# A gated recurrent cell beside attention and a mixture of experts: the product of the cell's state with the query is issued on GpSimd instead of VectorE

## The chip, the cores and the metric

The kernel runs on one core of one Trainium2 chip. The metric is the device time of one execution in microseconds (us); the median of three runs of the kernel before is 4725.95 us (4724.31 to 4727.84). In the rows, PE is TensorE, PEld its weight load, DVE is VectorE, ACT is ScalarE, POOL is GpSimd, SP is SyncE.

## What is computed

Two layers of a network on x of 32 x 256 x 128, float32. Each layer takes a layernorm of x and adds two branches to x. In the first layer the branches are a WKV time mixing and a mixture of 8 experts. In the second they are a recurrent cell and a block of causal attention with another mixture of 8 experts. The change lies in the cell. For each of 256 time steps, over 32 batch rows and 4 blocks, the cell keeps a 32 x 32 state S:

```python
retrieved = einsum('bnij,bnj->bni', S, kn)
outer     = (v - retrieved)[..., :, None] * kn[..., None, :]
S_upd     = tanh(beta[..., None] * S + outer)
S_new     = (1 - w) * S + w * S_upd
Sq        = einsum('bnij,bj->bni', S_new, q)
block_out = Sq * (Sq * sigmoid(Sq))
out       = einsum('bn,bnd->bd', softmax(logits), block_out)
```

Only `Sq` of the new state with the step's query is touched by the change. Nothing in the next step needs it; only the step's output does.

## The kernel before

The first layer and the second layer's inputs take the first part of the time (up to about 1400 us of the span). Then comes the loop of the second layer: `UNITS` = 16 units, each of 16 cell steps (`STEPS`, counted from 0) and, beside them, the attention and the experts of 2 batch rows (4 tiles of 128 tokens). The 128 partitions hold 4 blocks x 32 batch rows of the cell, and the state `St` is 128 x 1024 float32, the first slice of the buffer `SC`. The other slices of `SC` are `PRD`, `ZB`, `BS`, `TH` and `PQ`; the keys `KN`, values `VV`, queries `QQ` and decays `BT` of 16 steps lie in `HT`; `RET` is `NSC`. The profile calls them by these buffers.

Each engine has its own instruction stream, written by hand in the order in which it is issued, with semaphores between the engines. There is no scheduler.

One cell step on VectorE (`scan_step`) is: `PRD` = St x key (L780), `BS` = St x beta (L781), the row sums of `PRD` (L783), value minus these (L788), the outer product `ZB` (L791), `ZB += BS` in two halves (L795). ScalarE then takes the tanh of each half (L447) and scales it (L450). When a half of this is there, VectorE updates that half of the state (L803). Between these instructions, `beside_step` puts pieces of the attention and of the experts into slots 0 to 4: in steps 0 to 8 the maxima of the scores (L809, slots 1, 3 and 4; slot 1 and 3 of step s+1 and slot 4 of step s serve chunk s), in steps 12 to 15 the accumulation of the experts (L834).

`products(u, k)` (L761 to L764) forms `PQ` = St x query of step k: 128 x 1024 with the query broadcast over the rows. It is called in step k+1, after L795 and before slot 4, so before the state of step k is overwritten by L803 of step k+1; the last one of a unit, k = 15, comes after the last step, between two halves of the last expert's accumulation. It waits until TensorE has read the product before (`sq_summed`), for there is one `PQ`. TensorE's `sum_products` (L557) adds up the columns of `PQ` with 8 matmuls against the identity, at fixed places of its own order. VectorE reduces two steps' sums at a time (L769). L803 waits for `sq_product`, so that the state isn't overwritten while it is read.

TensorE's order in a unit: in steps 0 to 8 for each of 8 chunks the scores (L479 to L489), the transposes of the exponentials (L500), the products with the values (L512, L516) and, before the chunk's last transposes, `sum_products`; then the projections of the next unit's cell (L543), the router and, in steps 11 to 15, the experts' hidden layer and output (L566, L576) with a `sum_products` between them; at the end `sum_products` of steps 14 and 15 and the cell's output.

GpSimd does three short powers a unit: the norm of the keys (L325, 16 columns) and the reciprocal deviations of two layernorms (L232, 4 columns). Its whole loop is L323 to L330.

## Time and profile before

| | us |
|---|---|
| median of three runs | 4725.95 |
| span of the profiled execution (its own time, as the page gives it) | 4724.5 |
| PE busy | 3970.4 (84%) |
| DVE busy | 3490.1 (74%) |
| ACT busy | 2147.9 (45%) |
| POOL busy | 123.1 (3%), 85 instructions |
| L764, the product, on DVE | 312.7, 256 instructions |

Busy time is an average over stages. The loop of the second layer, from about 1404 us to 4660 us, has 16 units of some 201 to 210 us. Within a unit the engine that sets the pace changes, so a unit is to be read in stretches. The rows show the unit from 2424 us to 2629 us.

### The profile page before, as it was taken

What the parts mean: (1) busy time and instruction counts of PE and PEld (TensorE: products, weight loads), DVE (VectorE), ACT (ScalarE), POOL (GpSimd) and SP (SyncE); (2) the same over time, 40 slices, a digit from 0 to 9 for tenths busy, and PEclk for the clock granted to TensorE, in tenths of its full rate; (3) what the DMA queues carried; (4) which work ended last, traced back from release to release, by engine and by line L of the source; (5) the groups of instructions that cost most, each with busy time, mean ns of one, the idle gap of its engine ahead of it and who ended that gap; (6) DMA issues with size and microseconds to landing.
All of it is one profiled execution on the core that took longest, in us unless ns stands there. A gap on an engine that the chain in (4) does not pass through costs nothing.

```text
span 4724.5 us, 67499 instructions
## 1 busy us (share of the span) xinstructions
PE 3970.4 (84%) x23076; PEld 3095.3 (66%) x23076; DVE 3490.1 (74%) x6414; ACT 2147.9 (45%) x4922; POOL 123.1 (3%) x85
## 2 busy tenths in 40 slices
PE   4337999999989798887979879797988979888797
PEld 1115777777768576766867667586766757676675
DVE  8993222222238988888898898988889898898885
ACT  2222444444445454454545545454444545455452
POOL 0000000000000000000000000000000000000000
PEclk7668999999987887778777786877778777787777
DMA  2000000000000000000000000000000000000001
GB/s 64 0 0 18 0 0 0 0 0 0 0 18 1 1 1 1 1 1 1 1 1 1 1 2 1 1 1 1 1 1 1 1 1 1 1 1 1 1 1 36
DMA packets 13719, 20.08 MB, mean 4 GB/s; under 512 B 920, under 2 KB 10816, under 8 KB 12864
## 3 DMA queue, kind: packets, MB, share of 16 engines
q1 hardware_dynamic: 13376, 15.91, 1.1%
q8 instruction: 166, 2.72, 0.3%
q14 instruction: 177, 1.45, 0.1%
HBM read 11.72 MB, written 4.19 MB: 3 GB/s over the span
## 4 chain that ended last, share of the span: by engine, by line
issue 41%; PE 38%; DVE 18%; ACT 2%; POOL 2%; DVEq 0%; DMA 0%; POOLq 0%; SPq 0%; ACTq 0%
PE PB L557 10%; PE PB L489 6%; PE PB L516 6%; PE PB L500 5%; DVE NSC L783 3%; PE PB L512 3%; PE PB L482 3%; DVE SC L764 2%; DVE SC L803 2%; DVE SC L795 2%; PE PB L485 1%; DVE SC L780 1%; PE PB L576 1%; DVE RX L834 1%; POOL SM L325 1%
## 5 line engine op out<-in xcount | busy, mean ns | idle before, releaser
L557 PE MATMUL PB<-SC,CST 128*128 128x128 f32 x4096 | 750.2, 359 | 78.1 <-DVE SC L764 78.1
L557 PEld LDWEIGHTS PB<-SC,CST 128*128 128x128 f32 x4096 | 709.1, 268 | 135.6 <-issue 74.3
L1332 DVE SCALAR_TENSOR_TENSOR X<-PB,GATE,X 128x128 f32 (+1 forms) x512 | 144.2, 345 | 628.2 <-PE PB L1123 628.2
L1017 ACT ACTIVATE HT<-PB,CST 128x512 f32<-128x512 f32 x512 | 347.1, 689 | 498.9 <-PE PB L1088 497.2
L1123 PEld LDWEIGHTS PB<-W,HT 128*128 128x128 f32 x4096 | 478.9, 194 | 40.6 <-issue 38.3
L355 ACT ACTIVATE W<-PB,NM 128x128 f32<-128x128 f32 (+1 forms) x1024 | 418.0, 422 | 159.7 <-DVE NM L809 159.4
L365 ACT ACTIVATE W<-PB 128x512 f32<-128x512 f32 x384 | 229.9, 603 | 562.3 <-PE PB L516 328.9
L1123 PE MATMUL PB<-W,HT 128*128 128x128 f32 x4096 | 483.6, 278 | 0.0
L1088 PE MATMUL PB<-SC,W 128*128 128x512 f32 x1024 | 461.4, 596 | 0.0
L447 ACT ACTIVATE SC<-SC 128x512 f32<-128x512 f32 x512 | 301.3, 629 | 285.2 <-DVE SC L795 285.2
L576 PE MATMUL PB<-W,HT 128*128 128x128 f32 x2048 | 297.7, 307 | 113.0 <-DVE RX L834 98.5
L809 DVE TENSOR_REDUCE NM<-PB 128x2 f32<-128x512 f32 (+1 forms) x384 | 263.4, 686 | 170.3 <-PE PB L489 152.3
L576 PEld LDWEIGHTS PB<-W,HT 128*128 128x128 f32 x2048 | 282.2, 219 | 148.6 <-DVE RX L834 124.0
L516 PE MATMUL PB<-VT,W 128*128 128x8 f32 x2048 | 376.6, 293 | 0.0
L803 DVE SCALAR_TENSOR_TENSOR SC<-SC,SM 128x512 f32<-128x512 f32 x512 | 361.1, 749 | 11.1 <-ACT SC L450 10.0
L516 PEld LDWEIGHTS PB<-VT,W 128*128 128x128 f32 x2048 | 348.9, 241 | 0.0
L450 ACT ACTIVATE SC<-SC,SM 128x512 f32<-128x512 f32 x512 | 339.4, 713 | 0.0
L489 PE MATMUL PB<-W,QM 32*128 32x256 f32 x1024 | 335.6, 452 | 0.0
L795 DVE TENSOR_TENSOR SC<-SC 128x512 f32<-128x512 f32 x512 | 329.8, 687 | 0.6
L1088 PEld LDWEIGHTS PB<-SC,W 128*128 128x128 f32 x1024 | 188.0, 191 | 199.8 <-issue 199.8
L780 DVE TENSOR_TENSOR SC<-SC,HT 128x1024 f32<-128x1024 f32 x256 | 313.5, 1225 | 6.6
L764 DVE TENSOR_TENSOR SC<-SC,HT 128x1024 f32<-128x1024 f32 x256 | 312.7, 1222 | 6.4 <-PE PB L557 6.4
(261 smaller groups left out, 5900.9 us busy)
## 6 DMA issues: line engine op xcount, KB each, us to landing
W<-in_W SPq DMA_DIRECT2D x2, 2048.0 KB
out<-X SPq DMA_DIRECT2D x16, 256.0 KB, 2.3
W<-in_W1b SPq DMA_DIRECT2D x1, 1024.0 KB
W<-in_W2b SPq DMA_DIRECT2D x1, 1024.0 KB
X<-in_x SPq DMA_DIRECT2D x1, 512.0 KB, 4.6
WC<-in_WC SPq DMA_DIRECT2D x1, 264.0 KB
WA<-in_WA SPq DMA_DIRECT2D x1, 256.0 KB, 2.6
CST<-in_CST SPq DMA_DIRECT2D x1, 234.5 KB, 2.9
```

What stands on the lines that cost most here:

```text
L355: last = nc.scalar.activation(PEX[:, j, n * w:(n + 1) * w], PB[j][:, n * w:(n + 1) * w], ACT.Exp, bias=NM[:, j, n:n + 1], accum_out=RS[:, ...
L489: last = nc.tensor.matmul(PB[j][:, n * T:(n + 1) * T], QM[q0:q1, h, b * T + P:b * T + 2 * P], KT[q0:q1, b * T:b * T + T], start=False, sto ...
L516: last = nc.tensor.matmul(PB[5][:, P + o:P + o + HD], PTS[:, 1 + h // 2, col:col + P], VT[:, 2 * b + kt, o:o + HD], start=(kt == 0), stop= ...
L557: last = nc.tensor.matmul(PB[7][:, (k % 2) * P:(k % 2 + 1) * P].rearrange("p (i l) -> p i l", l=4), ident, pq[:, :, 4 * m:4 * m + 4], star ...
L576: last = nc.tensor.matmul(yb[:, i * P:(i + 1) * P], HT[:, e % 2, c * TOK + i * P:c * TOK + (i + 1) * P], W2[:, e * H1C + c, :], start=(c = ...
L764: V.tensor_tensor(v3(PQ), v3(St), bi(QQ[:, k, :]), ALU.mult).then_inc(sig["sq_product"], 1)
L780: m = ch.mark(V.tensor_tensor(v3(PRD), v3(St), bi(KN[:, st, :]), ALU.mult))
L795: V.tensor_tensor(rows(ZB, h), rows(ZB, h), rows(BS, h), ALU.add).then_inc(sig["z_ready"], 1)
L803: ch.updated = ch.mark(V.scalar_tensor_tensor(rows(St, h), rows(St, h), SM16[:, 6, st:st + 1], rows(TH, h), ALU.mult, ALU.add))
L1017: nc.scalar.activation(HT[:, e % 2, c * TOK:(c + 1) * TOK], PB[c][:, :], ACT.Relu, bias=CST[:, C_B1 + k:C_B1 + k + 1]).then_inc(sig["b_h"], 1)
L1088: nc.tensor.matmul(PB[c][:, :], W1[:, k * P:(k + 1) * P], XU, start=True, stop=True).then_inc(sig["b_hp"], 1)
L1123: last = nc.tensor.matmul(yb[:, i * P:(i + 1) * P], HT[:, e % 2, c * TOK + i * P:c * TOK + (i + 1) * P], W2[:, e * H0C + c, :], start=(c = ...
```

## The change

The product is taken out of VectorE's stream and put into GpSimd's. GpSimd issues it as soon as both halves of the state are updated (a new semaphore, `s_updated`, counted by L803 in place of VectorE's own chain) and TensorE has read the product before. VectorE waits on `s_updated` where it waited on its own chain. The 16 products of a unit stand behind the first two powers of GpSimd's loop; the third power (`h_rstd`) stands behind the product of step 9. The last product of a unit no longer splits the last expert's accumulation. `PER_CELL` only counts the chain's increments.

```diff
-PER_CELL = 167
+PER_CELL = 135
 CELL_SEMS = (
...
-    "z_ready", "th_done", ...
+    "s_updated", "z_ready", "th_done", ...
...
         def cell_pool(pool):
+            def products(u, k):
+
+                pool.wait_ge(sig["s_updated"], 2 * (u * STEPS + k) + 2)
+                pool.wait_ge(sig["sq_summed"], 1 + u * STEPS + k)
+                nc.gpsimd.tensor_tensor(v3(PQ), v3(St), bi(QQ[:, k, :]), ALU.mult).then_inc(sig["sq_product"], 1)
+
             with pool.Fori(0, UNITS) as u:
...
-                pool.wait_ge(sig["h_var"], u + 1)
-                rstd_pow(RSTD[:, :], VE[:, :], TILES, sig["h_rstd"])
+                pool.wait_ge(sig["vq_copied"], u + 1)
+                for k in range(STEPS):
+                    products(u, k)
+                    if k == 9:
+                        pool.wait_ge(sig["h_var"], u + 1)
+                        rstd_pow(RSTD[:, :], VE[:, :], TILES, sig["h_rstd"])
...
-            def products(u, k):
-
-                dve.wait_ge(sig["sq_summed"], 1 + u * STEPS + k)
-                V.tensor_tensor(v3(PQ), v3(St), bi(QQ[:, k, :]), ALU.mult).then_inc(sig["sq_product"], 1)
-
...
                 if st >= 1:
-                    ch.reach(ch.updated)
+                    dve.wait_ge(sig["s_updated"], 2 * (u * STEPS + st))
...
-                if st >= 1:
-                    products(u, st - 1)
                 beside(4)
                 if st >= 1:
                     dve.wait_ge(sig["sq_product"], u * STEPS + st)
                 for h in range(2):
                     dve.wait_ge(sig["w_ready"], 2 * (u * STEPS + st) + h + 1)
-                    ch.updated = ch.mark(V.scalar_tensor_tensor(rows(St, h), rows(St, h), SM16[:, 6, st:st + 1],
-                                                                rows(TH, h), ALU.mult, ALU.add))
+                    V.scalar_tensor_tensor(rows(St, h), rows(St, h), SM16[:, 6, st:st + 1],
+                                           rows(TH, h), ALU.mult, ALU.add).then_inc(sig["s_updated"], 1)
...
-                add_expert(u, E - 1, (0, 1))
-                ch.reach(ch.updated)
-                products(u, STEPS - 1)
-                add_expert(u, E - 1, (2, 3))
+                add_expert(u, E - 1, range(TILES))
```

What moves, on VectorE first: step 12 of a unit from the sum of `ZB` to the update of the state. Before:

```order
L795 TENSOR_TENSOR SC<-SC 128x512 [waits dve_chain]
L795 TENSOR_TENSOR SC<-SC 128x512
L763 REGISTER_ALU
L764 TENSOR_TENSOR SC<-SC,HT 128x1024 [waits sq_summed]
L829 REGISTER_ALU [waits h_gate]
L834 SCALAR_TENSOR_TENSOR RX<-PB,GATE,RX 128x128 [waits m_y]
L834 SCALAR_TENSOR_TENSOR RX<-PB,GATE,RX 128x128 x3
L802 ISA [waits sq_product]
L803 SCALAR_TENSOR_TENSOR SC<-SC,SM 128x512 [waits w_ready]
```

The same place in the changed kernel, and on into step 13 (its lines are 3 to 5 higher: L800 was L795, L837 was L834, L806 was L803, L785 was L780):

```order
L800 TENSOR_TENSOR SC<-SC 128x512 [waits dve_chain]
L800 TENSOR_TENSOR SC<-SC 128x512
L832 REGISTER_ALU [waits h_gate]
L837 SCALAR_TENSOR_TENSOR RX<-PB,GATE,RX 128x128 [waits m_y]
L837 SCALAR_TENSOR_TENSOR RX<-PB,GATE,RX 128x128 x3
L805 REGISTER_ALU [waits sq_product]
L806 SCALAR_TENSOR_TENSOR SC<-SC,SM 128x512 [waits w_ready]
L805 REGISTER_ALU
L806 SCALAR_TENSOR_TENSOR SC<-SC,SM 128x512 [waits w_ready]
L832 REGISTER_ALU
L837 SCALAR_TENSOR_TENSOR RX<-PB,GATE,RX 128x128 [waits m_acc,m_y]
L785 TENSOR_TENSOR SC<-SC,HT 128x1024 [waits s_updated]
```

L764 is gone between the sum and the expert's accumulation, and the next step's first product of the state waits on the new semaphore. Now the head of GpSimd's loop in the changed kernel, which before held only the powers:

```order
L331 TENSOR_TENSOR SM<-SM,CST 128x16 [waits p_ss]
L232 TENSOR_TENSOR RSTD<-VE,CST 128x4 [waits f_var]
L325 ISA [waits vq_copied]
L326 REGISTER_ALU [waits s_updated]
L327 TENSOR_TENSOR SC<-SC,HT 128x1024 [waits sq_summed]
L325 ISA
L326 REGISTER_ALU [waits s_updated]
L327 TENSOR_TENSOR SC<-SC,HT 128x1024 [waits sq_summed]
```

The multiplication of 128 x 1024 now stands there 16 times a unit, each behind the update of the state and behind TensorE's sum of the product before.

## Rows read from the trace of the kernel before

**Rows 1.** Windows: us, PE, PEld, DVE, ACT, POOL busy (count), PE clock, DMA, GB/s.
```profile
2463.00:2553.00 90.00, 89.31 (x496) 77.57 (x499) 72.29 (x96) 48.95 (x148) 0.00 (x0) 0.71 0.00 1
2553.00:2613.00 60.00, 48.84 (x370) 37.42 (x362) 59.66 (x109) 26.02 (x48) 1.41 (x1) 0.92 0.00 1
```

**Rows 2.** Group of L764 on VectorE: busy, mean ns | idle before.
```profile
L764 DVE TENSOR_TENSOR SC<-SC,HT 128x1024 f32<-128x1024 f32 x256 | 312.7, 1222 | 6.4 <-PE PB L557 6.4
```

**Rows 3.** Timeline of VectorE, step 12: start us, us, instruction.
```profile
2576.79 1.23 DVE L780 TENSOR_TENSOR SC<-SC,HT 128x1024 f32<-128x1024 f32 x1
2577.94 1.22 DVE L781 TENSOR_TENSOR SC<-SC,HT 128x1024 f32<-128x1024 f32 x1
2579.07 1.21 DVE L783 TENSOR_REDUCE NSC<-SC 128x32 f32<-128x1024 f32 x1
...
2581.80 1.29 DVE L795 TENSOR_TENSOR SC<-SC 128x512 f32<-128x512 f32 x2
2583.01 1.22 DVE L764 TENSOR_TENSOR SC<-SC,HT 128x1024 f32<-128x1024 f32 x1
...
2585.18 1.41 DVE L803 SCALAR_TENSOR_TENSOR SC<-SC,SM 128x512 f32<-128x512 f32 x2
```

**Rows 4.** Timeline of ScalarE, step 12: the scaling that L803 waits for.
```profile
2583.66 1.32 ACT L450 ACTIVATE SC<-SC,SM 128x512 f32<-128x512 f32 x2
```

**Rows 5.** Chain that ended last, step 1: start us, us, what.
```profile
2446.01 0.61 DVE NM L809
...
2447.72 1.12 PE PB L500 x4
```

**Rows 6.** Chain that ended last, end of the unit.
```profile
2613.71 3.68 PE PB L576 x16
2617.39 1.80 PE PB L557 x16
2619.21 1.24 DVE SC L764
```

**Rows 7.** Group of POOL's 4-column powers, 16 units and 16 before them.
```profile
L232 POOL TENSOR_TENSOR RSTD<-VE,CST 128x4 f32<-128x4 f32 x48 | 54.9, 1144 | 3079.7 <-DVE VE L222 3079.7
```

**Rows 8.** Timeline of POOL: L973 and the three powers of one unit.
```profile
371.64 5.43 POOL L973 TENSOR_TENSOR W<-W,NSC 128x32 f32<-128x32 f32 x1 [62.01 <-DVE W L1296]
...
2426.18 2.90 POOL L325 TENSOR_TENSOR SM<-SM,CST 128x16 f32<-128x16 f32 x1 [68.91 <-DVE SM L691]
2429.04 1.01 POOL L232 TENSOR_TENSOR RSTD<-VE,CST 128x4 f32<-128x4 f32 x1
2561.01 1.41 POOL L232 TENSOR_TENSOR RSTD<-VE,CST 128x4 f32<-128x4 f32 x1 [130.97 <-DVE VE L222]
```

**Rows 9.** Timeline of VectorE beside the first and the last of these powers.
```profile
2427.92 0.42 DVE L712 TENSOR_TENSOR CMP<-CMP,CST 128x256 f32<-128x256 f32 x1
...
2560.86 1.29 DVE L795 TENSOR_TENSOR SC<-SC 128x512 f32<-128x512 f32 x2
```

**Rows 10.** Timeline of TensorE and VectorE in steps 10, 14 and 15.
```profile
2555.87 3.52 PE L557 MATMUL PB<-SC,CST 128*128 128x128 f32 x16
...
2559.23 1.21 DVE L791 TENSOR_TENSOR SC<-NSC,HT 128x1024 f32<-128x1024 f32 x1
...
2597.90 1.95 PE L557 MATMUL PB<-SC,CST 128*128 128x128 f32 x16
...
2601.11 0.20 DVE L788 TENSOR_TENSOR NSC<-HT,NSC 128x32 f32<-128x32 f32 x1
...
2606.69 1.95 PE L557 MATMUL PB<-SC,CST 128*128 128x128 f32 x16
...
2610.08 1.23 DVE L783 TENSOR_REDUCE NSC<-SC 128x32 f32<-128x1024 f32 x1
...
2611.47 0.20 DVE L788 TENSOR_TENSOR NSC<-HT,NSC 128x32 f32<-128x32 f32 x1
```

**Rows 11.** Timeline of VectorE, step 4: the maxima that wait for TensorE's scores.
```profile
2482.53 0.69 DVE L809 TENSOR_REDUCE NM<-PB 128x2 f32<-128x512 f32 x1 [2.83 <-PE PB L489]
```

More of the change, by code:

```diff
@@ L43 @@
 C_END = C_EPS + 1
-PER_CELL = 167
+PER_CELL = 135
 CELL_SEMS = (
     "scaled", "p_proj", "p_copied", "p_b", "p_bt", "p_ss", "p_norm", "p_lc", "p_le", "vq_copied", "p_beta",
-    "z_ready", "th_done", "w_ready", "sq_product", "sq_summed", "sq_reduced", "sq_ready", "sq_t", "bo_ready", "co_ready", "co_copied",
+    "s_updated", "z_ready", "th_done", "w_ready", "sq_product", "sq_summed", "sq_reduced", "sq_ready", "sq_t", "bo_ready", "co_ready", "co_copied",
     "f_var", "f_rstd", "f_xn", "f_tr", "f_xa", "f_q", "f_k", "f_v", "f_vt",
```

## Prediction

> **What bounds the kernel now.** I read the stage first, since the change lies in the loop of 16 units alone. The windows of one unit [rows 1] split it in two. In the attention stretch (steps 3 to 9) TensorE is busy 89.31 of 90 us and VectorE only 72.29: TensorE sets the pace, and VectorE waits for scores, 2.83 us in step 4 [rows 11]. In the stretch of steps 10 to 15 VectorE is busy 59.66 of 60 us: there VectorE sets the pace, and there the product that goes away stands on its path. Two shorter places are read from the chain of waits. In step 1 the attention is set going by a maximum on VectorE, at 2446.01, through ScalarE to TensorE's transposes at 2447.72 [rows 5]. At the unit's end the chain is TensorE's last expert, the sum of product 14, product 15 on VectorE, and its sum [rows 6].
>
> **What the removal gives.** One product costs 1.22 us on VectorE, 256 of them 312.7 us [rows 2], and frees 1.13 us of issue: L834, next after L764, would follow L795 at once [rows 3]. In the attention stretch this is worth nothing, because TensorE has no gap there. In steps 10 to 15 the cover behind it counts: L803 also waits for ScalarE's scaling. In step 12 the two scalings start at 2583.66 and take 1.32 us together [rows 4], so the first half is there at about 2584.35. L803 stood at 2585.18 [rows 3]; with 1.13 less it would be ready at 2584.05, but starts at 2584.4. The gain is 0.75 us, not 1.13. I take this for steps 11 to 14: 3.0 us a unit (bounds: 0, and 4 x 1.13 = 4.5). Step 15's gain is worth nothing, since TensorE's last expert is released before its product [rows 6]. Step 10 is counted below.
>
> **What one product costs on GpSimd.** No row shows a multiplication there. The rows are powers: 1.01 us for 4 columns, 2.90 for 16, 5.43 for 32 [rows 8], which lie on a line of 0.38 us plus 0.158 us a column. That slope is the power's arithmetic, not a multiplication's. The nearest row by form is L764's own 1.22 us, the lower end; the upper end is 2.90, the longest row in GpSimd's loop. I take 2.4 us, in the upper half, because every POOL row is slow for its width; some 0.3 of it is the fixed part before any data is read, so 2.1 us of reading. The Trainium skill ("GPSIMD Engine Reference", section 3.1) gives 4497 ns against VectorE's 2293 for 2048 columns; the estimate from that page is 1.96 x 1.22 = 2.4 us, so the sum by it would be the same.
>
> **Whether the two engines hinder each other.** This decides the sign, and the trace of before has a witness. The 48 powers of 4 columns take 54.9 us [rows 7], which is 32 at 1.01 and 16 at 1.41. The long ones are the `h_rstd` of each unit. At 2561.01 it starts inside the first of two L795 [rows 8, 9], an instruction with two inputs from SBUF that had begun at 2560.86. The halves of an L795 pair start some 0.6 us apart, so the first was done reading at about 2561.45: just the 0.40 us by which the power is longer. So GpSimd's reads wait for the running two-input instruction of VectorE and are let in **before the next one**, though that was queued directly behind. In the other direction, the 2.90 us power at 2426.18 has L712, again two inputs, inside it at an ordinary 0.42 us [rows 8, 9]: once GpSimd has read its few columns, VectorE is free. A product reads 2 x 1024 columns, so I expect it to hold VectorE's two-input instructions up for its whole reading, 2.1 us.
>
> The Trainium skill ("SBUF — State Buffer", section "Who interferes with whom") says that a VectorE instruction with two SBUF inputs and a GpSimd instruction that reads SBUF block each other, and that the holder keeps the port for its whole instruction. The 0.40 us agrees with the first half; L712 inside the 2.90 us power does not agree with the second. By the page's letter each hold is 2.4 instead of 2.1 us, and the sum below would come to about 4918 us.
>
> **Where the products fall now.** GpSimd starts product k once the state of step k is updated and the sum of product k-1 is done. By unit:
>
> - Steps 11, 12, 13: the state comes last. GpSimd asks while L780 runs, gets in behind it, and L781 waits (2576.79 and 2577.94 in step 12, [rows 3]). VectorE is in order, so L783 and all behind it wait: 3 x 2.1 = 6.3 us.
> - Step 14: the sum before comes last, at 2597.90 + 1.95 = 2599.85 [rows 10]. The product runs to 2602.25 beside L783, which has one input, and holds L788, due at 2601.11 - 0.75: 1.8 us.
> - Step 15: the sum is done at 2606.69 + 1.95 = 2608.64, L781 keeps the product out until its end at 2610.08 - 0.75 = 2609.3; it ends reading at 2611.4 and holds L788, due at 2611.47 - 0.75: 0.7 us.
> - Step 10: the sum is done at 2555.87 + 3.52 = 2559.39, the product gets in after L791 (2559.23 + 1.13 of issue) at 2560.35 and holds L795, due at 2560.86 [rows 9, 10], until 2562.45: 1.6 us. The `h_rstd` power stands behind it, 1.0 us, and is ready at 2563.5, under L795's cover. Half a microsecond comes back from the missing L764: 1.1 us.
> - Step 1: product 0 holds L781 and with it the maximum that sets the attention going [rows 5]: 2.1 us.
> - Steps 2 to 9: the sum before comes last, so the product falls on L788 to L795 or into VectorE's wait for scores. 2.83 us of such a wait [rows 11] and the 1.13 us from L764 cover it: nothing. If the cover is short by 1 us a step, seven steps cost 7 us a unit, 112 in all.
> - The end: product 15 stood between two sums, 1.24 us on the chain [rows 6]; now 2.4 us: 1.2 us more. Joining the last expert's two halves is free, as VectorE waits for TensorE there.
>
> The new semaphore replaces a wait of the same kind: nothing. GpSimd's first two powers come after the previous unit's product 15 and before any product: nothing.
>
> **Sum**: 6.3 + 1.8 + 0.7 + 1.1 + 2.1 + 1.2 - 3.0 = 10.2 us a unit, 163 in 16. The profiled execution has a span of 4724.5, 1.5 under the median of the runs; 4724.5 + 163 + 1.5 = **4889 us**. Ends: a product of 1.22 us (0.9 of reading) gives 2.7 + 0.7 + 0 + 0 + 0.9 + 0 - 3.0 = 1.3 a unit, 4747; one of 2.90 (2.6) gives 7.8 + 2.3 + 1.2 + 1.6 + 2.6 + 1.7 - 3.0 = 14.2, 4953.
>
> **Rivals.**
> *The other side, faster*: GpSimd takes the port column by column between VectorE's reads, or yields to it, so that VectorE is never held. For it: L712 and its neighbours lose nothing inside a 2.90 us power. Against it: the power that waited 0.40 us, 16 of 16. Then step 10 gains nothing (the power stands behind the product), steps 11 to 14 gain 3.0, the end loses 1.2: -1.8 a unit, 4724.5 - 29 + 1.5 = 4697. It decides while the seven collisions outside steps 2 to 9 cost less than 1.8 us together, 0.26 each.
> *A milder hold*: VectorE keeps the port through L780 and L781, issued back to back on one wait, and GpSimd gets in behind both, beside L783 with its one input (1.13 of issue). Steps 11 to 13 then lose 1.0 each, step 1 nothing: 1.1 + 3.0 + 1.8 + 0.7 + 1.2 - 3.0 = 4.8 a unit, 4803. For it: the pair shares no wait in between. Against it: L795's halves are such a pair too, and the power got in between.
> *No change that shows*: holds and gains cancel, 1.8 us a unit of holds with a product near 1.22.
>
> **How the numbers follow.** 4889 has 0.62, with a range of its own of 4747 to 4953; the milder hold 0.16; faster 0.17; no change 0.05. A measurement of this kernel can tell about 0.2%, 9.5 us. So slower by more than that has 0.62 + 0.16 = 0.78, faster 0.17, within it 0.05. The range from 4720 to 4960 holds the first two cases and no change, and leaves out the faster case and a little at the top.
>
> **What would show it.** In the changed kernel's profile: POOL with 256 multiplications, each 2 to 3 us or longer where it had to wait; L786 (L781 before) longer than 1.22 us, or with a gap ahead of it, in steps 11 to 13; L793 (L788 before) late in steps 14 and 15; steps 11 to 13 of some 11.5 to 12.5 us instead of 10 to 11; the attention stretch as long as before; the last sum of a unit some 1.2 us later behind the one before it. I am wrong if L785 and L786 still follow each other at 1.13 us with POOL busy beside them, and wrong on size if POOL's product is far from 2.4 us, or if VectorE's wait for scores in the attention goes to zero, for then TensorE waits for VectorE there.

## The result, and the profile after

The changed kernel takes **4794.54 us** (median of 4 runs, 4793.36 to 4795.17), the kernel before 4725.13 us in the same comparison (4711.61 to 4727.84): a ratio of 1.0144, 95% interval 1.0124 to 1.0165. It is slower by 69 us. The forecast was slower by 163 us: the sign was right, and the time lies inside the range given, but the size was more than twice what came.

The page of the kernel after, span and busy times:

```profile
span 4792.5 us, 67739 instructions
...
PE 3955.3 (83%) x23076; PEld 3057.2 (64%) x23076; DVE 3541.0 (74%) x6158; ACT 2153.5 (45%) x4922; POOL 854.6 (18%) x341
```

VectorE lost 256 instructions of 312.7 us in sum [rows 2], and yet it is busy 51 us longer than before. The groups say with what. First four groups of the kernel before (busy us, mean ns | idle before):

```profile
L795 DVE TENSOR_TENSOR SC<-SC 128x512 f32<-128x512 f32 x512 | 329.8, 687 | 0.6
...
L791 DVE TENSOR_TENSOR SC<-NSC,HT 128x1024 f32<-128x1024 f32 x256 | 312.8, 1222 | 3.3
...
L781 DVE TENSOR_TENSOR SC<-SC,HT 128x1024 f32<-128x1024 f32 x256 | 312.4, 1220 | 0.0
...
L788 DVE TENSOR_TENSOR NSC<-HT,NSC 128x32 f32<-128x32 f32 x256 | 47.0, 184 | 2.2
```

The same four after (L800, L796, L786, L793), with GpSimd's product (L327) and VectorE's row sum (L788):

```profile
L327 POOL TENSOR_TENSOR SC<-SC,HT 128x1024 f32<-128x1024 f32 x256 | 730.5, 2854 | 2324.7 <-PE PB L567 1837.7 <-DVE SC L806 486.9
...
L796 DVE TENSOR_TENSOR SC<-NSC,HT 128x1024 f32<-128x1024 f32 x256 | 434.1, 1696 | 3.3
...
L786 DVE TENSOR_TENSOR SC<-SC,HT 128x1024 f32<-128x1024 f32 x256 | 415.4, 1623 | 0.0
...
L800 DVE TENSOR_TENSOR SC<-SC 128x512 f32<-128x512 f32 x512 | 353.7, 731 | 0.6
...
L788 DVE TENSOR_REDUCE NSC<-SC 128x32 f32<-128x1024 f32 x256 | 310.1, 1211 | 0.0
...
L793 DVE TENSOR_TENSOR NSC<-HT,NSC 128x32 f32<-128x32 f32 x256 | 106.7, 417 | 2.2
```

The two-input instructions grew: L786 by 103 us, L796 by 121, L793 by 60, L800 by 24, together 308. Some 137 of this fall in steps 2 to 9, 103 on L786 in steps 1, 11 and 12, 30 on L796 in step 10 and 38 on L793 in steps 13 to 15. Another instruction with two inputs in SBUF, the sum L923 at the unit's end, grew by 19 (1.89 us for 0.69). What went and what came nearly cancel: the durations of all VectorE instructions add up to 3920 us before and 3924 after. The page's 51 us are more because it counts the overlap of queued instructions once, and 430 us overlapped before, 383 after. The row sum L788, with one large input, did not grow at all (1211 ns, and 1214 before). GpSimd's own product takes 2.85 us in the mean.

VectorE in steps 12 and 13 of one unit (start us, us, instruction), to be set beside [rows 3]:

```profile
2604.03 1.23 DVE L785 TENSOR_TENSOR SC<-SC,HT 128x1024 f32<-128x1024 f32 x1
2605.18 3.37 DVE L786 TENSOR_TENSOR SC<-SC,HT 128x1024 f32<-128x1024 f32 x1
...
2614.21 1.42 DVE L806 SCALAR_TENSOR_TENSOR SC<-SC,SM 128x512 f32<-128x512 f32 x2 [0.68 <-ACT SC L460]
...
2615.80 1.21 DVE L785 TENSOR_TENSOR SC<-SC,HT 128x1024 f32<-128x1024 f32 x1
2616.94 1.22 DVE L786 TENSOR_TENSOR SC<-SC,HT 128x1024 f32<-128x1024 f32 x1
2618.07 1.21 DVE L788 TENSOR_REDUCE NSC<-SC 128x32 f32<-128x1024 f32 x1
...
2619.46 0.96 DVE L793 TENSOR_TENSOR NSC<-HT,NSC 128x32 f32<-128x32 f32 x1
```

GpSimd beside it, products 11, 12 and 15 (in brackets how long GpSimd was idle, and who released it):

```profile
2604.16 3.31 POOL L327 TENSOR_TENSOR SC<-SC,HT 128x1024 f32<-128x1024 f32 x1 [8.83 <-DVE SC L806]
2617.27 3.10 POOL L327 TENSOR_TENSOR SC<-SC,HT 128x1024 f32<-128x1024 f32 x1 [9.80 <-PE PB L567]
...
2647.56 2.34 POOL L327 TENSOR_TENSOR SC<-SC,HT 128x1024 f32<-128x1024 f32 x1 [6.12 <-DVE SC L806]
```

Step 12 goes as the forecast said. GpSimd asks at 2604.16 while L785 runs, gets in behind it, and L786 stands for 3.37 us in place of 1.22: a hold of 2.15 us. At 2647.56, when VectorE is at L837 (`RX<-PB,GATE,RX`, with one of its tiles in PSUM), the product takes 2.34 us. Step 13 is not the forecast. The product comes at 2617.27, 1.5 us into the step and after L786's start; it reads beside the row sum, and all that it holds is L793, for 0.77 us (0.96 in place of 0.19).

Step 10 of the same unit, GpSimd and VectorE:

```profile
2583.96 2.37 POOL L327 TENSOR_TENSOR SC<-SC,HT 128x1024 f32<-128x1024 f32 x1 [10.29 <-PE PB L567]
...
2584.21 3.20 DVE L796 TENSOR_TENSOR SC<-NSC,HT 128x1024 f32<-128x1024 f32 x1
...
2587.83 1.29 DVE L800 TENSOR_TENSOR SC<-SC 128x512 f32<-128x512 f32 x2
```

Here the product comes ahead of the outer product L796 and holds it for some 2.0 us; L800, which the forecast had held, takes its usual 1.29. TensorE's sum of the product before had stood 1.6 us into the step [rows 10] and stands at 1.0 now.

From the start of each L780 (L785 after) on VectorE's timeline to the next, the mean over 16 units gives the time of every step. "Forecast" is the prediction's sum, its gains of 0.75 taken off each of steps 11 to 14:

| us per unit | before | after | change | forecast |
|---|---|---|---|---|
| step 1 | 10.34 | 12.38 | +2.04 | +2.1 |
| steps 2 to 9 | 100.3 | 98.1 | -2.2 | 0 |
| step 10 | 11.41 | 12.62 | +1.21 | +1.1 |
| steps 11 and 12 | 21.12 | 23.89 | +2.77 | +2.7 |
| step 13 | 10.69 | 10.71 | +0.02 | +1.35 |
| step 14 | 10.36 | 10.43 | +0.07 | +1.05 |
| step 15 and the unit's end | 30.61 | 31.03 | +0.42 | +1.9 |

With 0.06 less in step 0 that is 4.3 us a unit, 68 us in 16, as the two spans differ (4792.5 - 4724.5). Steps 1 and 10 to 12 came in the size that was forecast. What is missing, some 95 us, lies in three places: steps 2 to 9 (2.2 us a unit, 35 in all), steps 13 and 14 (2.3 us, 37), the unit's end (1.5 us, 24).

**Steps 2 to 9** are a matter of TensorE's clock. Windows over steps 2 to 9 of two units of the kernel before (columns as in [rows 1]):

```profile
1634.42:1731.71 97.29, 95.21 (x562) 81.10 (x561) 83.47 (x109) 56.30 (x170) 0.00 (x0) 0.76 0.00 1
1835.88:1943.28 107.40, 106.71 (x561) 90.44 (x560) 83.82 (x109) 55.96 (x169) 0.00 (x0) 0.67 0.00 1
```

Windows over steps 3 and 4 of the first, and of the second:

```profile
1644.76:1657.09 12.33, 12.33 (x66) 10.24 (x65) 10.69 (x14) 7.28 (x23) 0.00 (x0) 0.74 0.01 1
1657.09:1668.76 11.67, 11.67 (x71) 9.82 (x71) 10.37 (x14) 7.28 (x23) 0.00 (x0) 0.83 0.00 1
...
1846.22:1858.51 12.29, 12.29 (x66) 10.21 (x65) 10.69 (x14) 7.28 (x23) 0.00 (x0) 0.74 0.00 1
1858.51:1872.73 14.22, 14.22 (x61) 11.91 (x61) 10.45 (x13) 7.28 (x23) 0.00 (x0) 0.53 0.00 1
```

Both units do the same work, VectorE's and ScalarE's busy times agree, and TensorE is busy throughout step 3 at the same clock of 0.74. Then in step 4 one unit is granted 0.83 and the other 0.53, close to the lower of the two levels (1.2 GHz of 2.4), and the second takes 10 us longer. So the units of the kernel before (201 to 212 us long) come in kinds: 96 to 98 us at 0.76 or 0.77 (9 of 16 in this profile), 101 to 104 at 0.70 to 0.72 (4), and 107 at 0.67 (3). In the kernel after, 15 of 16 units are of the first kind; one of them:

```profile
2064.91:2162.81 97.90, 95.14 (x562) 80.94 (x561) 83.37 (x101) 56.70 (x170) 22.04 (x8) 0.76 0.00 1
```

Kind against kind the stretch went from 97.29 to 97.90 us: the forecast's "nothing" within 0.6 us, although GpSimd holds VectorE there for some 8.6 us a unit (137 in 16). The 35 us are the other kinds' absence. The unit from which the prediction took its rows was one at 0.71 [rows 1].

**The end**: TensorE's last sum before, which follows [rows 6], and TensorE in steps 12 and 15 after:

```profile
2620.49 2.05 PE L557 MATMUL PB<-SC,CST 128*128 128x128 f32 x16 [1.32 <-DVE SC L764]
```

```profile
2615.24 1.95 PE L567 MATMUL PB<-SC,CST 128*128 128x128 f32 x16
...
2643.53 2.05 PE L586 MATMUL PB<-W,HT 128*128 128x128 f32 x16 [3.36 <-DVE RX L837]
...
2649.96 2.05 PE L567 MATMUL PB<-SC,CST 128*128 128x128 f32 x16 [2.58 <-POOL SC L327]
```

The last expert takes 2.05 us where it took 3.68: the same 16 matmuls at the higher level. It does so in 16 of 16 units after; before it took 3.4 to 3.8 us in 15 of 16. That hides what the product costs there, but by less than the expert's own 1.63 us. From the start of the last expert to that of the last sum it is 6.78 us before (2613.71 to 2620.49) and 6.43 after. In c1, the kernel before with a delay in step 1 (see the experiments), one unit has its last expert at 2.05 us too:

```profile
1794.59 2.05 PE L577 MATMUL PB<-W,HT 128*128 128x128 f32 x16 [3.36 <-DVE RX L839]
...
1800.99 2.05 PE L558 MATMUL PB<-SC,CST 128*128 128x128 f32 x16 [1.94 <-DVE SC L765]
```

That is 6.40 us (6.35 in two units of c2). So in the order of the kernel before the higher level is worth some 0.4 us, and at like clock the two kernels differ by less than 0.1 at this place. What is left of the change, +0.42, is the hold of L793 in step 15: the last expert starts 6.65 us into the step, and 5.89 before.

### The profile page after: what moved, and what is told of

It is laid out like the page before. It is cut to its first block, busy times and chain, and to the rows that moved or that the text cites. A ratio compares the mean times of both kernels' runs of the same rounds, so it can differ in the third digit from the quotient of the medians.

```text
span 4792.5 us, 67739 instructions
## 1 busy us (share of the span) xinstructions
PE 3955.3 (83%) x23076; PEld 3057.2 (64%) x23076; DVE 3541.0 (74%) x6158; ACT 2153.5 (45%) x4922; POOL 854.6 (18%) x341
## 4 chain that ended last, share of the span: by engine, by line
issue 40%; PE 38%; DVE 13%; ACT 6%; POOL 3%; DVEq 0%; DMA 0%; POOLq 0%; ACTq 0%; SPq 0%
PE PB L567 10%; PE PB L499 6%; PE PB L526 5%; PE PB L510 4%; PE PB L492 3%; DVE NSC L788 2%; PE PB L522 2%; ACT SC L457 2%; POOL SC L327 2%; ACT SC L460 2%; DVE SC L806 2%; DVE SC L800 1%; PE PB L495 1%; DVE NSC L793 1%; DVE SC L785 1%
## 5 line engine op out<-in xcount | busy, mean ns | idle before, releaser
L327 POOL TENSOR_TENSOR SC<-SC,HT 128x1024 f32<-128x1024 f32 x256 | 730.5, 2854 | 2324.7 <-PE PB L567 1837.7
L567 PE MATMUL PB<-SC,CST 128*128 128x128 f32 x4096 | 733.5, 353 | 69.6 <-POOL SC L327 41.4
L567 PEld LDWEIGHTS PB<-SC,CST 128*128 128x128 f32 x4096 | 693.9, 262 | 122.6 <-POOL SC L327 44.7
L1123 PEld LDWEIGHTS PB<-W,HT 128*128 128x128 f32 x4096 | 478.9, 194 | 40.6 <-issue 38.3
L1123 PE MATMUL PB<-W,HT 128*128 128x128 f32 x4096 | 483.6, 278 | 0.0
L806 DVE SCALAR_TENSOR_TENSOR SC<-SC,SM 128x512 f32<-128x512 f32 x512 | 361.8, 748 | 149.1 <-ACT SC L460 149.1
L796 DVE TENSOR_TENSOR SC<-NSC,HT 128x1024 f32<-128x1024 f32 x256 | 434.1, 1696 | 3.3
L586 PE MATMUL PB<-W,HT 128*128 128x128 f32 x2048 | 285.1, 298 | 164.2 <-DVE RX L837 103.3
L786 DVE TENSOR_TENSOR SC<-SC,HT 128x1024 f32<-128x1024 f32 x256 | 415.4, 1623 | 0.0
L586 PEld LDWEIGHTS PB<-W,HT 128*128 128x128 f32 x2048 | 267.3, 210 | 205.2 <-DVE RX L837 132.8
L526 PE MATMUL PB<-VT,W 128*128 128x8 f32 x2048 | 365.8, 288 | 0.0
L800 DVE TENSOR_TENSOR SC<-SC 128x512 f32<-128x512 f32 x512 | 353.7, 731 | 0.6
L526 PEld LDWEIGHTS PB<-VT,W 128*128 128x128 f32 x2048 | 337.3, 234 | 0.0
L785 DVE TENSOR_TENSOR SC<-SC,HT 128x1024 f32<-128x1024 f32 x256 | 313.1, 1223 | 6.6
```

Source lines behind the costliest of these rows:

```text
L327: nc.gpsimd.tensor_tensor(v3(PQ), v3(St), bi(QQ[:, k, :]), ALU.mult).then_inc(sig["sq_product"], 1)
L526: last = nc.tensor.matmul(PB[5][:, P + o:P + o + HD], PTS[:, 1 + h // 2, col:col + P], VT[:, 2 * b + kt, o:o + HD], start=(kt == 0), stop= ...
L567: last = nc.tensor.matmul(PB[7][:, (k % 2) * P:(k % 2 + 1) * P].rearrange("p (i l) -> p i l", l=4), ident, pq[:, :, 4 * m:4 * m + 4], star ...
L586: last = nc.tensor.matmul(yb[:, i * P:(i + 1) * P], HT[:, e % 2, c * TOK + i * P:c * TOK + (i + 1) * P], W2[:, e * H1C + c, :], start=(c = ...
L786: ch.done(V.tensor_tensor(v3(BS), v3(St), bj(BT[:, st, :]), ALU.mult))
L796: m = ch.mark(V.tensor_tensor(v3(ZB), bj(RET[:, 1, :]), bi(KN[:, st, :]), ALU.mult))
```

## The experiments

### Does GpSimd's reading hold VectorE?

a1 replaces the product by a write of the same size:

```diff
-                nc.gpsimd.tensor_tensor(v3(PQ), v3(St), bi(QQ[:, k, :]), ALU.mult).then_inc(sig["sq_product"], 1)
+                pool.nop(nofuse=True)
+                nc.gpsimd.memset(PQ, 0.0).then_inc(sig["sq_product"], 1)
```

> GpSimd fills PQ with zeros instead of multiplying: it waits and signals at the same places, but reads nothing from SBUF; the cell's output leaves the product out. Theory (GpSimd's reading holds VectorE's two-input instructions, 2.15 us each): the second product of the state (1.22 us alone, up to 3.38 in the changed kernel) never goes over 1.3 us, steps 1, 11 and 12 come back to about 10.3, 10.2 and 9.4 us, the time falls by about 16 x 9 = 145 us, to 4650 (4680 if the attention eats step 1's part). Rival (the product is simply late, through its semaphore and its length): the second product of the state stays as it is, and only the end of the unit gains, 16 x 1.5 = 24 us: 4770.

Measured: 4623.89 us (one run), 26 below the 4650 expected. Its groups on GpSimd and VectorE, and the timelines of ScalarE and of VectorE in step 12 of one unit:

```profile
L787 DVE TENSOR_TENSOR SC<-SC,HT 128x1024 f32<-128x1024 f32 x256 | 311.6, 1217 | 0.0
...
L328 POOL MEMSET SC<- 128x1024 f32 x256 | 243.9, 953 | 2650.2 <-PE PB L568 2227.3 <-DVE SC L807 422.9
...
L794 DVE TENSOR_TENSOR NSC<-HT,NSC 128x32 f32<-128x32 f32 x256 | 46.1, 180 | 2.2
```

```profile
2553.29 0.60 ACT L387 ACTIVATE HT<-PB 128x512 f32<-128x512 f32 x1 [3.71 <-PE PB L577]
2554.08 0.60 ACT L387 ACTIVATE HT<-PB 128x512 f32<-128x512 f32 x1 [0.20 <-PE PB L577]
2554.58 1.14 ACT L458 ACTIVATE SC<-SC 128x512 f32<-128x512 f32 x2
2555.62 1.32 ACT L461 ACTIVATE SC<-SC,SM 128x512 f32<-128x512 f32 x2
```

```profile
2556.36 1.41 DVE L807 SCALAR_TENSOR_TENSOR SC<-SC,SM 128x512 f32<-128x512 f32 x2 [1.79 <-ACT SC L461]
```

Every hold is gone (L787, which is L786 after, is back at 1.217 us), with GpSimd writing 1024 columns in the same places. So it is the reading that holds (the write is also shorter; that the hold goes by how much is read is shown by a2). The run also gives the bare worth of taking the product off VectorE: steps 13 and 14 are 0.77 us shorter each than before (9.92 and 9.59), as the forecast's 0.75 had it. But steps 11 and 12 together are not shorter at all (21.05 against 21.12): what step 11 gains, step 12 waits. There the state's update waits 1.79 us for ScalarE, whose tanh stands behind a gelu of the experts that came late from TensorE.

a2 computes half of each product:

```diff
-                nc.gpsimd.tensor_tensor(v3(PQ), v3(St), bi(QQ[:, k, :]), ALU.mult).then_inc(sig["sq_product"], 1)
+                nc.gpsimd.tensor_tensor(v3(PQ)[:, 0:NS // 2, :], v3(St)[:, 0:NS // 2, :], bi(QQ[:, k, :])[:, 0:NS // 2, :], ALU.mult).then_inc(sig["sq_product"], 1)
```

> GpSimd multiplies 16 of the 32 rows, 512 columns; the other half of PQ stays zero, so half of the output's sums is left out. Theory: the hold halves, the second product of the state goes up to 2.3 us instead of 3.38, steps 1, 11 and 12 lose 1.07 us less each, steps 13 and 14 lose nothing any more, the end of the unit gains 1.1: 16 x 6.6 = 105 us, 4690 (4706 if the attention eats step 1's part). Rival (a fixed cost for each product, a semaphore or a switch between the engines): the longest second product stays near 3.4 us; the time stays above 4770.

Measured: 4715.71 us (one run).

```profile
L327 POOL TENSOR_TENSOR SC<-SC,HT 128x512 f32<-128x512 f32 x256 | 423.0, 1652 | 2551.3 <-PE PB L567 2163.8 <-DVE SC L807 387.5
...
L787 DVE TENSOR_TENSOR SC<-SC,HT 128x1024 f32<-128x1024 f32 x256 | 363.1, 1418 | 0.0
...
L794 DVE TENSOR_TENSOR NSC<-HT,NSC 128x32 f32<-128x32 f32 x256 | 46.0, 180 | 2.2
```

L787's excess over a1's is 51 us, half of the changed kernel's 103: the hold scales with what is read. L794 is not held any more, for a half product has been read before the row sum ends; steps 13 and 14 are as in a1 (9.92 and 9.59). The total came out 26 us higher than expected. Against the changed kernel the attention lost 12 us (5 of 16 units at 0.71 to 0.72, and 2 at 0.74), steps 11 and 12 gained 1.5 us a unit where 2.1 were expected, and the end gained 0.3 in place of 1.1.

### Can the expensive places be left out?

a3 puts the products 0, 9, 10 and 11 back on VectorE (used in steps 1, 10, 11, 12), where the holds cost most:

```diff
+ON_VECTOR = (0, 9, 10, 11)
...
-                    products(u, k)
+                    if k not in ON_VECTOR:
+                        products(u, k)
...
+                if st - 1 in ON_VECTOR:
+                    products_vector(u, st - 1)
```

> The products of steps 0, 9, 10 and 11, the four that GpSimd reads in front of VectorE's two-input instructions on the path, go back to VectorE at their old place; the other 12 of a unit stay on GpSimd. Theory: steps 1, 10, 11 and 12 come back to the durations of the kernel before (10.3, 11.4, 11.1, 10.0), 16 x 6.0 = 96 us: 4698 if TensorE keeps the granted clock of 0.76 in the attention stretch, about 4735 if that falls back to the mix of 0.67 to 0.76 of the kernel before. Rival (the loss is spread over all products, late products): a quarter of it goes, 17 us: 4777.

Measured: 4771.35 us (4753.8 to 4788.5), ratio 1.0101 [1.007, 1.0131]. The steps did what was expected: 1, 10, 11 and 12 take 10.34, 11.43, 11.11 and 10.08 us, within 0.1 of before, which is worth 96 us against the changed kernel. The time did not follow. In the profiled execution (4788.5 us, the slowest of the four) half of the units have the attention at 0.70 to 0.71 (104 us; 100.7 in the mean over 16), and the last expert takes 2.5 to 3.5 us in 15 of 16, so that step 15 with the end takes 33.3 us. These two took some 77 us back, step 14 another 9 (10.98 us for 10.43).

The run also shows that GpSimd is not always let in between two queued instructions. Product 12 and VectorE's first two of step 13 (L792 is L785 after, L793 is L786):

```profile
1980.94 4.58 POOL L328 TENSOR_TENSOR SC<-SC,HT 128x1024 f32<-128x1024 f32 x1 [24.32 <-DVE SC L815]
...
1980.96 1.21 DVE L792 TENSOR_TENSOR SC<-SC,HT 128x1024 f32<-128x1024 f32 x1
1982.09 1.22 DVE L793 TENSOR_TENSOR SC<-SC,HT 128x1024 f32<-128x1024 f32 x1
```

The product starts 0.02 us ahead of L792, and yet both go first at their ordinary length; it takes 4.58 us. So in 12 of 16 units, with starts from 0.02 us ahead of L792 to 0.03 behind it. In steps 1, 11 and 12 of the changed kernel the product starts 0.12 or 0.13 us behind the first of the pair and gets in between, 48 of 48 times; in its step 13 of the first unit it starts 0.59 us behind and waits for L786 as well (3.97 us). In d1, below, it starts 0.10 ahead and holds the first. What decides between these is not shown.

a4 keeps all products on GpSimd, but lets each of 0 to 14 start only after VectorE's second product of the state (L786) is done:

```diff
-                pool.wait_ge(sig["s_updated"], 2 * (u * STEPS + k) + 2)
+                if k < STEPS - 1:
+                    pool.wait_ge(sig["bs_ready"], u * STEPS + k + 2)
+                else:
+                    pool.wait_ge(sig["s_updated"], 2 * (u * STEPS + k) + 2)
...
-                ch.done(V.tensor_tensor(v3(BS), v3(St), bj(BT[:, st, :]), ALU.mult))
+                V.tensor_tensor(v3(BS), v3(St), bj(BT[:, st, :]), ALU.mult).then_inc(sig["bs_ready"], 1)
```

> Products 0 to 14 on GpSimd wait for the second product of the state of the next step (a semaphore of its own), not for the state's update, so that GpSimd starts reading beside the one-input row sum. Nothing is left out. Theory: the second product of the state is never held; step 1 loses next to nothing (the maxima read PSUM), steps 11 and 12 lose about 1.0 instead of 2.1, the rest as in the changed kernel: 16 x 4.1 = 66 us less, 4728. Rival (late products): it starts 2.3 us later, so it can only be slower: 4794 or more.

Measured: 4799.91 us (4795.28 to 4811.95), ratio 1.0177 [1.0148, 1.0206]; nothing gained. VectorE in step 1 of one unit (L789 is L786 after, L796 is L793):

```profile
2471.43 1.22 DVE L789 TENSOR_TENSOR SC<-SC,HT 128x1024 f32<-128x1024 f32 x1
...
2474.29 0.92 DVE L796 TENSOR_TENSOR NSC<-HT,NSC 128x32 f32<-128x32 f32 x1
```

The mechanism was right: the second product of the state is not held, the subtraction behind the row sum is, for 0.74 us, and step 1 is 1.4 us shorter than in the changed kernel, step 11 1.0; but step 12, where 1.1 was expected, gained nothing (11.90 for 11.75). The loss came at the end: step 15 with the end takes 34.4 us against 31.0, with the last expert at 2.8 us and the sums after it at the lower clock too. I had priced the steps alone.

### Why do steps 13 and 14 cost nothing?

d1 gives the products 11 and 13 a second buffer, so that 11 to 14 need not wait for TensorE's sum of the product just before:

```diff
+        PQ2 = W1[:, 2048:3072]
...
-                pool.wait_ge(sig["sq_summed"], 1 + u * STEPS + k)
-                nc.gpsimd.tensor_tensor(v3(PQ), v3(St), bi(QQ[:, k, :]), ALU.mult).then_inc(sig["sq_product"], 1)
+                pool.wait_ge(sig["sq_summed"], (0 if 11 <= k <= 14 else 1) + u * STEPS + k)
+                nc.gpsimd.tensor_tensor(v3(PQ2 if k in (11, 13) else PQ), v3(St), bi(QQ[:, k, :]), ALU.mult).then_inc(sig["sq_product"], 1)
```

> The changed kernel with a second buffer for products 11 and 13, so that the products 11 to 14 wait only for the state's update and for the sum of the product two before, not for the sum just before. Theory (in the changed kernel the products of steps 13 and 14 cost nothing because they wait for TensorE's sum and so start after VectorE's second product of the state, L786): now they start with that step's first instructions and hold L786 for 2.15 us as in steps 11 and 12, in place of 0.77 us on the subtraction behind the row sum: steps 13, 14 and 15 each about 1.4 us longer (10.7 to 12.1, 10.4 to 11.8), 3 x 1.4 x 16 = 67 us, about 4860, less or more by what the clock does. Rival (those steps have slack and hide a hold): 10.7 and 10.4 stay, 4795.

Measured: 4948.72 us (4942.77 to 4950.93), ratio 1.0494 [1.0457, 1.053]: 154 us more than the changed kernel. GpSimd and VectorE in step 13 (L786 in this run is L785 after, the step's first instruction):

```profile
2656.09 2.35 POOL L328 TENSOR_TENSOR SC<-SC,HT 128x1024 f32<-128x1024 f32 x1 [8.37 <-DVE SC L807]
...
2656.19 3.34 DVE L786 TENSOR_TENSOR SC<-SC,HT 128x1024 f32<-128x1024 f32 x1
```

The product is released by the state and starts 0.1 us before the step's first instruction, which it holds for 2.12 us. Steps 13 and 14 take 12.05 and 11.71 us, 1.34 and 1.28 more than in the changed kernel, where 1.4 was expected. So they had no slack; the late sum had put the product where it does little harm. Step 15 loses the same: its last expert starts 8.0 us into the step for 6.65. These three holds are some 64 of the 154 us. The rest goes with the clock: the last expert takes 3.78 us in 16 of 16 units (step 15 with the end 35.0 us, +4.0, where 1.4 was expected), and 11 of 16 units have the attention at 0.71 to 0.72 (101.6 us in the mean, +3.4).

### What does the last product of a unit cost?

c3 leaves the products 0 to 14 on GpSimd and puts 15 back between the last expert's halves:

```diff
-                for k in range(STEPS):
+                for k in range(STEPS - 1):
                     products(u, k)
...
-                add_expert(u, E - 1, range(TILES))
+                add_expert(u, E - 1, (0, 1))
+                dve.wait_ge(sig["s_updated"], 2 * (u * STEPS + STEPS))
+                dve.wait_ge(sig["sq_summed"], u * STEPS + STEPS)
+                V.tensor_tensor(v3(PQ), v3(St), bi(QQ[:, STEPS - 1, :]), ALU.mult).then_inc(sig["sq_product"], 1)
+                add_expert(u, E - 1, (2, 3))
```

> The changed kernel with the last product of each unit (15) back on VectorE, between the halves of the last expert's sum as in the kernel before; GpSimd keeps products 0 to 14. My reading that the GpSimd product costs 1.2 us at the unit's end at like clock: step 15 with the end goes from 31.0 to 29.8 us and the time to 4775. Rival (what the changed kernel gained at the end hangs on that product's place: TensorE's last expert is back at the lower clock, 3.7 us instead of 2.05): 31 us or more, 4795 to 4800.

Measured: 4819.04 us (4808.39 to 4822.07), ratio 1.021 [1.016, 1.026]; slower than the changed kernel by 24 us, where 20 us of gain were expected. Both theories were half right. TensorE at the end of one unit:

```profile
2438.01 2.05 PE L586 MATMUL PB<-W,HT 128*128 128x128 f32 x16 [3.36 <-DVE RX L837]
...
2443.58 2.05 PE L567 MATMUL PB<-SC,CST 128*128 128x128 f32 x16 [1.74 <-DVE SC L923]
```

From the last expert's start to the last sum's start it is 5.57 us; in the changed kernel, with the same 2.05, it is 6.43. So at like clock the place on GpSimd costs 0.86 us a unit, not 1.2. The units whose last expert took 2.05 us (8 of 16) end in 30.0 to 30.4 us against 31.0. But in the others it took 2.5 to 3.8 us, and 7 of 16 had the attention at 0.71 or 0.72.

### Does the pace alone move the clock?

c1 and c2 are the kernel before, with delays on VectorE and nothing on GpSimd: c1 repeats L781 1.5 times in step 1, c2 does so in steps 1 and 12 and repeats it once in 10 and 11.

```diff
+EXTRA = {1: (8, 4), 10: (8,), 11: (8,), 12: (8, 4)}
...
+                for f in EXTRA.get(st, ()):
+                    ch.done(V.tensor_tensor(v3(BS)[:, 0:f * NS // 8, :], v3(St)[:, 0:f * NS // 8, :],
+                                            bj(BT[:, st, :])[:, 0:f * NS // 8, :], ALU.mult))
+                    ch.settle()
```

> The kernel before with 1.5 more instructions like L781 on VectorE in step 1 of every unit (one of 1024 columns and one of 512, into the same buffer, ahead of the right one): a delay of about 2.1 us where the hold had put 2.15, and nothing on GpSimd. Step 1 should go from 10.34 to 12.4 us by either theory. Theory (the delay ahead of the attention is what put 15 of 16 units into the kind with the clock at 0.76): steps 2 to 9 get 2 us shorter per unit, and the time stays near 4725. Rival (the kinds of unit have nothing to do with when VectorE works): the attention's kinds stay as mixed as before, 16 x 2.1 = 33 us on top, 4758.

Measured: 4723.1 us (median of 10 runs, 4718.07 to 4737.06) against 4719.14 (23 runs, 4691.16 to 4744.58), ratio 1.0011 [0.9987, 1.0034]. Step 1 went to 12.33 us, 32 us in sum, and steps 10 to 14 did not change by more than 0.06, but the time did not move. Steps 2 to 9 are 98.2 us in the mean against 100.3, with 13 of 16 units at 0.74 to 0.77. So most of the 32 us were given back without GpSimd. That it was in steps 2 to 9 one profile can't show: the kernel before had 97.2 us there without any delay in another execution (b0).

> The kernel before with such extra instructions on VectorE in steps 1 and 12 (1.5 each) and 10 and 11 (1 each): the steps get about as long as with the products on GpSimd (12.4, 12.6, 12.2, 11.8 us against 10.34, 11.41, 11.11, 10.00), with no product there. By the sum of the steps 16 x (2.1 + 1.2 + 1.1 + 1.8) = 99 us. Theory (the pace alone sets the kinds of unit): steps 2 to 9 give 35 us back, 4725 + 99 - 35 = 4789, about the time of the changed kernel. Rival (GpSimd's own work is needed for it): 4824.

Measured: 4815.23 us (4809.16 to 4833.91), ratio 1.022 [1.0169, 1.0271], between the two expectations. 12 of 16 units have the attention at 0.76 to 0.77 and last 206.5 to 208.4 us, as the changed kernel's do (207.8 to 208.7 but for the first); the other 4 last 213 to 215 us. But the steps that were delayed grew by 6.45 us a unit, 103 us in 16, and the median is 96 us above the kernel before: here hardly anything was given back. And 12 of 16 units at the higher clock are no more than b0 has without delays (15). So whether delays on VectorE alone make the changed kernel's even pace stays open.

b0 is the kernel before, once more, with a profile:

> The kernel before, unchanged, for a second table of its units. Theory (the attention of a unit has a few lengths set by the clock, their mix differs from execution to execution, and every other step repeats): steps 0, 1 and 10 to 14 within 0.1 us of the first profile, steps 2 to 9 at 97, 101 or 107 us by unit in another mix, and the time within 4691 to 4745. Rival (the mix is fixed): the same units in the same order, 4725.

Measured: 4686.98 us (one run).

```profile
2038.80:2136.09 97.29, 95.17 (x562) 81.03 (x561) 83.46 (x109) 56.25 (x170) 0.00 (x0) 0.76 0.00 1
```

15 of 16 units are at 0.76 or 0.77 and none at 0.67. In a unit at 0.76 the attention stretch is as long as in the first profile (97.29 us), and its mean over 16 units falls from 100.3 to 97.2 us. Steps 1, 10, 11, 13 and 14 repeat to 0.01 us; step 12 (10.20 against 10.00) and the end (31.16 against 30.61) do not. With one unit of another kind in each, this execution is the changed kernel's partner at like clock: 4794.5 - 4687.0 = 107.6 us, 6.7 us a unit. It is also the fastest of the 59 recorded of the kernel before. Between medians the move costs 64 to 76 us (4718 to 4731 before), so the mix hides a third of it.

### Can the product be split between the two engines?

In a5 GpSimd makes half of each product, behind VectorE's second product of the state as in a4, and VectorE the other half after slot 4; nothing is left out.

```diff
+                V.tensor_tensor(v3(PQ)[:, NS // 2:, :], v3(St)[:, NS // 2:, :], bi(QQ[:, k, :])[:, NS // 2:, :],
+                                ALU.mult).then_inc(sig["sq_product"], 1)
...
-                pe.wait_ge(sig["sq_product"], u * STEPS + k + 1)
+                pe.wait_ge(sig["sq_product"], 2 * (u * STEPS + k) + 2)
```

> Each product of 0 to 15 cut in two halves of 512 columns: GpSimd makes one half, only after VectorE's second product of the state (L781) is done, VectorE makes the other half in the place of the whole one, after its work beside the step's last wait. Nothing is left out. Theory (only two-input instructions of VectorE that GpSimd's reading meets are held; a half of 1.3 us that starts behind L781 meets the row sum, which is not held): steps 1 and 10 to 14 take 0.4 to 0.6 us less than in the kernel before, 16 x 6 x 0.4 = 38 us, about 4690, with 20 us either way for the clock of the attention. Rival (a wait on GpSimd's half, or a held instruction behind it, eats the half): 4725 or more.

Measured: 4731.85 us (12 runs, 4716.84 to 4764.94), ratio 1.0045 [1.0016, 1.0075]: better than the changed kernel, not better than before. Steps 12 to 14 gain 0.2 to 0.3 us each, but steps 10 and 11 lose 0.9 and 0.5, and the end 1.6.

e1 cuts only the products 11, 12 and 13 (steps 12 to 14); the others stay whole on VectorE in their old place.

```diff
+HALVED = (11, 12, 13)
...
+                for k in HALVED:
+                    products(u, k)
...
+                m = NS // 2 if k in HALVED else 0
```

> The kernel before with only the products 11, 12 and 13 cut in halves (GpSimd makes one half of each behind VectorE's second product of the state in steps 12 to 14, VectorE the other half after its work beside the step's last wait); all other products whole on VectorE in their old place, nothing left out. From the steps of the run with all products halved (9.79, 10.38, 10.04 us in steps 12 to 14 against 10.00, 10.69, 10.36 before): 0.8 us per unit, 13 us, by the mix of the attention's kinds 4675 to 4735 with a median of 4706 against 4719. Rival (the mix decides): no difference that can be measured.

Measured: **4706.63 us** (12 runs, 4697.71 to 4723.81) against 4730.64 (17 runs), ratio 0.996 [0.9942, 0.9978]. It beats both kernels, though by little: steps 12 to 14 take 9.87, 10.37 and 10.30 us, 0.51 us a unit less in sum, 8 us in 16. Only these 8 of the 24 us between the medians are traced; the rest is put down to the mix, as the medians of the kernel before in five comparisons differ by 12 us themselves (4718 to 4731).

## Why the prediction was right in sign and wrong in size

The forecast of 163 us was 95 too high. The mechanism of the hold was right; three terms of the sum were wrong: the holds in steps 13 and 14, the nothing of steps 2 to 9, and the end.

**Right.** That GpSimd's reading holds VectorE's two-input instructions, and that in steps 1, 11 and 12 it is let in between two that stand queued: read from a 0.40 us wait of a four-column power [rows 8, 9], seen as 3.37 us of L786, and taken away by a1. That the row sum is not held. The hold of 2.1 us: 2.15 in steps 1, 11 and 12. The product of 2.4 us: 2.34. Step 1, step 10, and steps 11 and 12 together: 6.0 us of change for a forecast of 5.9. The faster rival fell with L786. So did the milder hold in these three steps: L785 and L786 are such a pair issued back to back, and GpSimd got in between. It is no rule, though: in 12 of 16 units of a3 GpSimd got in behind both, just as that rival had it. The prediction asked only that GpSimd starts while L785 runs; 0.12 us behind its start that was enough, 0.59 us behind it was not (step 13 of the changed kernel's first unit).

**Right in size, wrong in place**: step 10. The prediction held L795 (L800 after) for 1.6 us and gave half a microsecond back. Held was the outer product L796, for 1.9 us in the mean (3.09 for 1.21), and the missing L764 gave 0.7 back (a1: 10.73 for 11.41). That 1.2 came out for 1.1 is luck.

The Trainium skill ("SBUF — State Buffer", section "SBUF: two separate sides") has the holder keep the port for its whole instruction; by that step 1 would lose 2.34 us. It lost 2.15 of it in the hold and 2.04 in the step, so the trace stands nearer to reading alone, though 0.2 us apart. (With all seven holds at 2.4 us the prediction's sum by the Trainium skill is 4923, not 4918.)

**Wrong, first**: the step "Steps 11, 12, 13: the state comes last" for 13, and the 1.8 us of step 14. Both products came after L786 and held L793 for 0.77 us in place of 2.1 and 1.8. This just cancels the 0.77 that the missing L764 gives (a1). I had set TensorE's sum of the product before at its place in the trace of before. It moves with the change: after, in the unit shown, the sum of product 11 starts at 2615.24 and takes 1.95 us, so that `PQ` is free at about 2617.2, 1.4 us after step 13 has begun (2615.80). d1 shows that this timing is the whole difference: with the sum out of the way both steps cost 1.3 us more. This is 37 of the 95 us.

**Wrong, second**: "Steps 2 to 9: nothing". Kind against kind it is right (97.29 and 97.90 us). But the sum was made against one execution in which 7 of 16 units had a lower clock in the attention, and it took this as a property of the kernel. Its times lie between 4687 and 4748 us over all runs; the changed kernel's four lie within 2 us of each other. This is 35 of the 95 us. b0 shows that the kernel before can have the same mix, but in one of two profiles, and its execution is the fastest of 59. Whether the change brings its even mix about, as c1's delay in step 1 suggests and c2 does not, stays open.

**Wrong, third**: "The end: 1.2 us more", and "Step 15's gain is worth nothing". The 0.7 us of step 15 came as forecast (0.76). But the product's place on GpSimd costs 0.86 (c3), and the missing L764 of step 15 gives 0.8 of it back: with the last expert at 2.05 us, product 15 on VectorE and product 14 not, the stretch to the last sum takes 5.57 us (c3), with both on VectorE 6.40 (c1). The last expert's matmuls came at the higher level, 2.05 for 3.68 us, which gave another 0.4 (6.78 to 6.40). This is 24 of the 95 us. No row of before said that the level would rise.

**Right by cancelling**: steps 11 and 12. The 0.75 us of gain in each did not come (a1: 21.05 for 21.12), since step 12 waits for ScalarE behind a late gelu; but the same wait, 1.79 us in a1 and 0.68 after, took up some 1.1 us of the two holds. I read ScalarE's scaling where it stood and did not ask what would be late next.

**Open**: what decides which kind of clock a unit gets. In the two units of the kernel before VectorE, ScalarE and TensorE did the same up to the step in which the clock parted. The mix differs from profile to profile (units with the attention at 0.74 or more: 9 of 16 in the first of the kernel before, 15 in b0, 8 in a3, 5 in d1), and I can't say which way a change moves it.

## What to carry to other kernels

An instruction with two inputs from SBUF that is moved from VectorE to GpSimd need not be off VectorE's path: here a 2.34 us product stopped the two-input work that it met for up to 2.15 us, against 1.22 us for doing it on VectorE itself. Where TensorE sets the pace (steps 2 to 9) the holds cost next to nothing; where VectorE does, it counts on which instruction the start falls, to a tenth of a microsecond (a3, d1). If such work is to be split, let it start beside a one-input instruction that is as long as its reading (e1). And where a kernel's units come in several lengths with the clock, take the table of steps from units of one kind on both sides before explaining a difference, and profile the kernel before twice.

## What the runs showed of the hardware that was not expected

- GpSimd's write of 1024 columns took 0.95 us and held nothing; its multiplication of as many took 2.34 us and held VectorE for up to 2.15. A multiplication of 512 held L786 for half as long (51 us in sum for 103).
- The same multiplication went between two queued two-input instructions when it started 0.12 us behind the first (48 of 48), behind both when it started within 0.03 us of the first (12 of 12, a3), and ahead of both when it started 0.10 us ahead (d1, step 13: 16 of 16).
- TensorE's granted clock parted between two equal stretches, 0.83 and 0.53 in the same step of two units, after the same work. Its attention takes 107.40 us for it instead of 97.29: more than the whole move costs a unit (6.7).
- A delay of 2 us on VectorE in every unit (32 us in sum) cost 4 us, with an interval that holds zero.
